# Four tiles of squares, and another order of squares, copies and rotations, in the local layers

**Profiler page.** The page is one execution under the profiler, slowest core; times in us unless marked ns, Lnnn a source line. Parts: engine busy times, 40 slices in busy tenths (PEclk is TensorE's granted clock), DMA queues, the critical chain, the costliest instruction groups (busy, mean ns, idle before and its releaser), DMA issues. The chain is left out here.

```text
span 6542.7 us, 220416 instructions
## 1 busy us (share of the span) xinstructions
PE 5829.0 (89%) x79014; PEld 4221.1 (65%) x79014; DVE 4579.2 (70%) x12490; ACT 3879.8 (59%) x9762; POOL 2929.2 (45%) x4451
## 2 busy tenths in 40 slices
PE   6999969999988888888888888888888888598997
PEld 5777657776665666666666666666666666466665
DVE  5777457776667777777777777777777777488288
ACT  4777547773235666666666666666666666365365
POOL 0000010000006777777777777777777777230220
PEclk9999979999999999999999999999999999799899
DMA  1000101110013333333343334334333433110310
GB/s 36 30 30 32 39 14 34 35 34 14 10 47 95 99 89 92 105 92 89 85 112 89 88 94 106 89 89 106 89 89 89 109 92 85 31 35 26 88 32 24
DMA packets 297461, 435.51 MB, mean 67 GB/s; under 512 B 56750, under 2 KB 139966, under 8 KB 296318
## 3 DMA queue, kind: packets, MB, share of 16 engines
q1 hardware_dynamic: 280958, 405.64, 23.5%
q0 software_dynamic: 7936, 24.28, 1.2%
q10 hardware_dynamic: 8448, 4.20, 0.2%
HBM read 256.81 MB, written 111.28 MB: 56 GB/s over the span
## 5 line engine op out<-in xcount | busy, mean ns | idle before, releaser
L854 POOL TENSOR_TENSOR l_rot<-l_rot,l_by_sin 128x512 f32<-128x512 f32 x768 | 960.8, 1272 | 261.1 <-DVE l_by_sin L1275 260.5
L1271 DVE TENSOR_TENSOR l_rot<-bank,l_cos 128x512 f32<-128x512 f32 x768 | 522.0, 680 | 691.2 <-ACT l_squares L1135 684.2
L875 POOL TENSOR_TENSOR l_rot<-l_rot,l_norms 128x512 f32<-128x512 f32 x768 | 776.5, 1042 | 43.2 <-POOL l_norms L870 42.9
L947 PE MATMUL bank<-ident,l_rot 128*128 128x128 f32 x3072 | 453.4, 281 | 369.4 <-ACT l_v_rows L1141 367.6
L933 PE MATMUL bank<-w_w,l_x 128*128 (+1 forms) x1536 | 755.3, 614 | 9.8 <-DVE l_by_sin L1275 2.0
L947 PEld LDWEIGHTS bank<-ident,l_rot 128*128 128x128 f32 x3072 | 332.0, 141 | 489.0 <-issue 409.7
L1135 ACT ACTIVATE l_squares<-bank 128x512 f32<-128x512 f32 x768 | 463.8, 604 | 290.8 <-DVE l_square_sums L1282 246.0
L380 POOL DMA_DIRECT2D a_w<-in_a x23 | 13.1, 568 | 1327.5 <-PE bank L452 1204.3
L514 ACT ACTIVATE a_probs<-bank,a_neg_max 128x256 f32<-128x256 f32 x792 | 364.4, 472 | 274.4 <-DVE a_neg_max L572 274.4
L1275 DVE TENSOR_TENSOR l_by_sin<-bank,l_sin 128x512 f32<-128x512 f32 x768 | 522.8, 681 | 4.2 <-POOL l_rot L854 4.2
L882 POOL TENSOR_TENSOR l_probs<-l_probs,l_inverse 128x512 f32<-128x512 f32 x384 | 396.4, 1043 | 270.5 <-DVE l_inverse L1311 270.5
(11 more groups left out here) (280 smaller groups left out, 13756.8 us busy)
## 6 DMA issues: line engine op xcount, KB each, us to landing
l_v<-l_values SPq DMA_DIRECT2D x768, 256.0 KB, 4.6
l_values<-l_v_rows SPq DMA_DIRECT2D x192, 512.0 KB, 2.8
a_x<-normed_t SPq DMA_DIRECT2D x320, 128.0 KB, 2.0
l_stage_rows<-inner SPq DMA_DIRECT2D x98, 128.0 KB, 4.5
w_w<-in_w SPq DMA_DIRECT2D x6, 2048.0 KB, 10.2
l_shifted_half<-inner SPq DMA_DIRECT2D x98, 63.5 KB
f_w<-in_f SPq DMA_DIRECT2D x9, 514.5 KB, 3.3
a_w<-in_a POOLq DMA_DIRECT2D x18, 256.0 KB, 2.9
```

What stands on the lines that cost most here:

```text
L854: nc.gpsimd.tensor_tensor(rot[s][n][:], rot[s][n][:], by_sin[n % 2][:], ALU.add).then_inc(summed, 1)
L875: nc.gpsimd.tensor_tensor(mine, mine, along(norms[s][:, 8 * n:8 * n + 8], HD), ALU.mult)\
L947: last = nc.tensor.transpose(t_p[i][:, tile_of(n)], rot[s][2 * a + i][:, tile_of(n)], core.ident[:])
L1271: nc.vector.tensor_tensor(rot[s][2 * a + i][:], rows_p[i][:], cos[:, i, :], ALU.mult)
```

**Timings so far.**

- time before, median of 3 (lowest to highest): 6545.95 us (6543.94 to 6549.68)
- time of the profiled execution: 6544.37 us
- its span: 6542.7 us
- PE busy: 5829.0 us (89%)
- DVE busy: 4579.2 us (70%)
- ACT busy: 3879.8 us (59%)
- POOL busy: 2929.2 us (45%)

**Reference program.**

```python
def attn_layer(x, Wqkv, qs, ksc, Wo):
    qkv = x @ Wqkv
    q, k, v = jnp.split(qkv, 3, -1)
    ...
    q = l2norm(q) * qs
    k = l2norm(k) * ksc
    ...
    q = q * cos * scale + rotate_half(q) * sin * scale
    inv = 1.0 / scale
    k = k * cos * inv + rotate_half(k) * sin * inv
    out = local_attention(q, k, v)      # windows of 32, each also sees the window before it
    out = out.transpose(0, 2, 1, 3).reshape(b, n, INNER)
    return out @ Wo
...
for i in range(DEPTH):                  # DEPTH = 6
    x = attn_layer(shift_tokens(x), Wqkv[i], q_scale[i], k_scale[i], Wo[i]) + x
    x = ffn_layer(shift_tokens(x), ln_g[i], ln_b[i], W1[i], b1[i], W2[i], b2[i]) + x
```

**Modification.** The squares get four tiles, one for each tile of rows in a half, in place of two. The semaphore that a square waits for moves from the sums of the same half to those of the half before. ScalarE does both squares of `a` = 1 ahead of the two copies of the values, with the second square and, in the second half, the copy of the next input between. VectorE rotates the tiles of `a` = 1 right after the sums of the probabilities, and sums all four tiles of squares after that; in the second half the adding of the feed-forward's output and the row statistics stand between. Three constants of GpSimd, before of 32 columns each, are read as one column by broadcast.

```diff
@@ -666,12 +666,14 @@
         v_dram = [nc.dram_tensor(f"{name}_values{o}", (W + SEQ, QUAD), F32, kind="Internal").ap() for o in range(2)]
         scales, tables = sb("scales", [P, 2, QUAD]), [sb(n, [P, 2, QUAD]) for n in ("cos", "sin")]
         cos, sin = tables
-        squares = [sb(f"squares{i}", [P, QUAD]) for i in range(2)]
+        squares = [sb(f"squares{i}", [P, QUAD]) for i in range(4)]
         by_sin = [sb(f"by_sin{i}", [P, QUAD]) for i in range(2)]
         rot = [[sb(f"rot{i}_{n}", [P, QUAD]) for n in range(4)] for i in range(2)]
         square_sums = sb("square_sums", [P, 32])
         minus_x = [sb(f"minus_x{i}", [P, 32]) for i in range(2)]
-        step, twice, three, forty_thirds, eighty = (sb(n, [P, 32]) for n in ("step", "twice", "three", "forty_thirds", "eighty"))
+        step, twice = (sb(n, [P, 32]) for n in ("step", "twice"))
+        constants = sb("constants", [P, 3])
+        three, forty_thirds, eighty = (constants[:, n:n + 1] for n in range(3))
         ident_half, mask_half = sb("ident_half", [P, P], BF16), sb("mask_half", [P, QUAD], BF16)
         norms = [sb(f"norms{i}", [P, 32]) for i in range(2)]
         qk = [sb(f"qk{o}", [P, 2, 4, W + SEQ]) for o in range(2)]
@@ -859,14 +861,14 @@
                     pool.wait_ge(guessed, 2 * u + 2)
                     link(nc.gpsimd.tensor_tensor(step[:], guess[:], guess[:], ALU.mult))
                     link(nc.gpsimd.tensor_tensor(step[:], step[:], minus_x[s][:], ALU.mult))
-                    link(nc.gpsimd.tensor_tensor(step[:], step[:], three[:], ALU.add))
+                    link(nc.gpsimd.tensor_tensor(step[:], step[:], three.to_broadcast([P, 32]), ALU.add))
                     link(nc.gpsimd.tensor_tensor(guess[:], step[:], guess[:], ALU.mult))
 
                     link(nc.gpsimd.tensor_tensor(step[:], guess[:], guess[:], ALU.mult))
                     link(nc.gpsimd.tensor_tensor(step[:], step[:], minus_x[s][:], ALU.mult))
-                    link(nc.gpsimd.tensor_tensor(twice[:], step[:], forty_thirds[:], ALU.add))
+                    link(nc.gpsimd.tensor_tensor(twice[:], step[:], forty_thirds.to_broadcast([P, 32]), ALU.add))
                     link(nc.gpsimd.tensor_tensor(twice[:], twice[:], step[:], ALU.mult))
-                    link(nc.gpsimd.tensor_tensor(twice[:], twice[:], eighty[:], ALU.add))
+                    link(nc.gpsimd.tensor_tensor(twice[:], twice[:], eighty.to_broadcast([P, 32]), ALU.add))
                     link(nc.gpsimd.tensor_tensor(guess[:], twice[:], guess[:], ALU.mult))
                     pool.wait_ge(newton, 10 * (u + 1))
                     for n in range(4):
@@ -1131,8 +1133,8 @@
                 def square(u, a, i):
                     n = 4 * u + 2 * a + i
                     act.wait_ge(rows_filled, n + 1)
-                    reached(act, reduced, n - 1)
-                    nc.scalar.activation(squares[i][:], rows_p[i][:], ACT.Square).then_inc(squared, 1)
+                    reached(act, reduced, n - 3)
+                    nc.scalar.activation(squares[2 * a + i][:], rows_p[i][:], ACT.Square).then_inc(squared, 1)
 
                 def move_v(u, i, fill):
                     act.wait_ge(t_filled[i], 2 * (fill + 1))
@@ -1223,14 +1225,14 @@
                             square(h + 2, 0, 1)
                         exps(h, 0)
                         if not last:
-                            move_v(h + 2, 0, fill)
+                            square(h + 2, 1, 0)
                         exps(h, 1)
                         if not last:
                             if o == 1:
                                 move_x(g + 2, f_fill(g) + 2)
-                            square(h + 2, 1, 0)
+                            square(h + 2, 1, 1)
+                            move_v(h + 2, 0, fill)
                             move_v(h + 2, 1, fill)
-                            square(h + 2, 1, 1)
                         more = o == 0 or not last
                         if o == 0:
                             normalise_rows(g)
@@ -1279,8 +1281,9 @@
                         reached(dve, guessed, 2 * u)
                     for i in range(2):
                         n = 2 * a + i
+                        dve.wait_ge(squared, 4 * u + n + 1)
                         nc.vector.tensor_reduce(square_sums[:, 8 * n:8 * n + 8],
-                                                squares[i][:].rearrange("p (h d) -> p h d", d=HD), AX, ALU.add)\
+                                                squares[n][:].rearrange("p (h d) -> p h d", d=HD), AX, ALU.add)\
                             .then_inc(reduced, 1)
 
                 def guess_factors(u, s):
@@ -1369,7 +1372,7 @@
                     nc.vector.memset(eps[:], EPS)
                     nc.vector.memset(minus_one[:], -1.0)
                     for constant, value in ((three, 3.0), (forty_thirds, 40.0 / 3), (eighty, 80.0)):
-                        nc.vector.memset(constant[:], value)
+                        nc.vector.memset(constant, value)
                     for o in range(2):
                         nc.vector.memset(qk[o][:, :, :, 0:W], 0.0)
                     dve.sem_inc(added, 1)
@@ -1398,12 +1401,12 @@
                             hide_rows(g)
                         invert_sums(h, 1)
                         if not last:
-                            sum_squares(h + 2, 0)
+                            rotate(h + 2, o, 1)
                         if o == 1:
                             add_ffn(g)
                             row_stats(g + 1)
                         if not last:
-                            rotate(h + 2, o, 1)
+                            sum_squares(h + 2, 0)
                             sum_squares(h + 2, 1)
                             guess_factors(h + 2, o)
                         if o == 0:
```

**Outcome.** Run time went down by 3.9%.

| | before | after |
|---|---|---|
| time, median (lowest to highest) | 6547.4 us (6543.94 to 6549.68), 4 runs | 6288.12 us (6287.1 to 6288.74), 4 runs |
| span of the profiled execution | 6542.7 us | 6285.5 us |
| PE busy | 5829.0 us (89%) | 5840.4 us (93%) |
| DVE busy | 4579.2 us (70%) | 4644.1 us (74%) |
| ACT busy | 3879.8 us (59%) | 3891.2 us (62%) |

The ratio is 0.9605, with a 95% interval of 0.9593 to 0.9617: the kernel became faster by 259 us, which is 2.73 us for each of the 95 passes that carry the new order. The mean granted clock of TensorE is 0.973 in both, and TensorE's busy time is the same within 0.2%: work was not taken away, gaps were. In the local layers alone, from 2700 to 5300 us, TensorE was busy for 2310.75 of 2600 us before (89%) and for 2495.68 after (96%).

What follows compares the result with a forecast made beforehand. TensorE was taken to bound the local layers' pass, gapless but for its wait for ScalarE's copy of the values. Gains of 2.2 and 0.5 less 0.3 give 2.4 us, times 95 is 228 us: 6318 us, between 6260 and 6400.

Steps and rivals of the forecast that it cites:

- The path and the repeating pass: Local layers: one pass of two halves repeats every 37.57 us, 95 times, bounded by TensorE with one kind of wait.
- The first half, 2.2 us: First eight heads of a pass: ScalarE's second copy of the values ends near 4009.0 instead of 4011.25, 2.2 us gained.
- The second half, an estimated 0.5 us: Second eight heads of a pass: the copy of the next input stands between the squares; estimated gain 0.5 us.
- The 0.3 us taken back for GpSimd: Second half: GpSimd's chain starts about 1.5 us later, its weighting ends just about when TensorE asks; 0.3 us lost.
- The way to a slower kernel: Each pass: GpSimd costs 1.5 us, first copy 0.4 per half, second copy gains 1.3; 6640 us, chance of slower 0.04.
- VectorE's own work stays the same: VectorE in the local layers: the same work, only in another order.

**Why the prediction was right, and which term was off.**

**The main cause.** Before, ScalarE's square of the second pair of tiles stood until VectorE had summed what its tile held, and the copy of the values, for which TensorE waited, stood behind it in ScalarE's list. Two more tiles of squares take that standing still away. With the tiles alone (and the three constants, which were not run apart), and both orders of work as before, the kernel took 6289.68 us, against 6288.12 with the whole change and 6546.02 without; TensorE's waits for the copy fell from 2.62 + 1.25 to 0.93 + 0.29 us a pass. The new orders on ScalarE and VectorE, which the change's title names beside the tiles, bring nothing that can be told from the spread of the runs.

**The path and the repeating pass: right.** The prediction took the time as 95 passes of 37.57 us on TensorE, open only at one wait. Measured, the pass read in the trace takes 34.78 us, 2.79 less. Times 95 that is 265 us, and 259 were measured, 2.73 a pass; that the passes differ a little was not looked into. TensorE's busy share from 2700 to 5300 us rose from 89% to 96%.

**The first half, 2.2 us: right.** It was worked out from the starts of ScalarE's run of exp, squares and copies, taken as 0.50 us apart. The stretch from the first exp to the turn of the probabilities went from 7.97 to 5.67 us, 2.30 less. The starts were 0.48 to 0.52 us apart while one instruction shows 0.58 to 0.62. The Trainium skill (ScalarE: Activation LUTs, What ACT_TABLE_LOAD costs) says that ScalarE's instructions one behind another overlap by about 93 ns; the trace agrees, with 0.10 us. Adding up the lengths in place of the starts would have made the run of six half a microsecond too long, and the forecast gain that much too small (five times 0.10, an estimate). The first copy of the values came 0.45 us later behind the exp than before, as forecast, and that did not show.

**The second half, an estimated 0.5 us: right.** The same stretch there went from 5.86 to 5.24 us, 0.62 less. The copy of the next input, and an exp that waits for VectorE's shifted scores, keep ScalarE from closing up as it does in the first half.

**The 0.3 us taken back for GpSimd: the term that was wrong.** The prediction said that the row statistics start about 1.5 us later, that this brings GpSimd's weighting just to the point where TensorE asks for it, and took 0.3 us a pass off for that. The path through GpSimd is as it said, the delay is a little smaller, and the cost is not there. Against the kernel with VectorE's order alone put back, the statistics start 1.2 us later behind the exp of the second half (7.20 for 6.01 us). From them GpSimd runs nearly without a gap to the weighting in the next first half, and that still ends some 0.6 us before it is wanted; with the old order it is 1.5 us. With four extra operations there, about 1.3 us, the kernel took 6357.45 us, 69 us longer or 0.73 us a pass: 0.6 us were free. And with VectorE's order alone put back, and so the statistics early again, it took 6282.87 us, 5 us less than the whole change and not the 28 us less that 0.3 us a pass would be. "Just about" had been turned into a cost without being worked out; the sum without it, 2.7 times 95, is 257 us, and 259 were measured.

**The way to a slower kernel.** It had the later statistics cost all of their 1.5 us, the later first copy another 0.4 in each half, and the second copy bring only 1.3. None of it showed: the delay of the statistics spent slack of GpSimd and stopped 0.6 us short of the path, and the first copy's lateness went under in the wait for the second. In the second half that lateness was 2.3 us and not 0.4, as both squares and the copy of the next input now stand ahead (the copy starts 3.25 us behind the exp there, 0.98 before); even so the half became 0.62 us shorter. That the limit is near is shown by the run with 1.3 us more on GpSimd, of which more than half reached the total.

**"VectorE's own work stays the same": wrong, at no cost.** VectorE's busy time grew by 65 us; the last section shows where, and the trace shows nobody who waited for it.

**What was not tested.** What bounds the 34.78 us of a pass was not gone into beyond this: TensorE is busy for 96% of the time. TensorE's remaining waits for the copies are 0.44 + 0.63 us a pass; whether the difference of about 5 us between the two orders on VectorE is real stays open, and so does what the three constants are worth by themselves.

**What to carry to other kernels.**

An engine that works through a fixed list passes every wait on to all that stands behind it. Look for an instruction that stands idle for another engine while a third engine waits for something further down the same list. Giving the waiting instruction its own buffer removes the wait, while moving the late one ahead of it only picks who waits next (here that brought 93 us of the 259, with a new wait of 1.4 us one step further on).

Work out a run of small instructions from the distance of their starts, not from their lengths. And before a side chain is given a cost, compute when it ends and when its result is wanted: between them is slack that has to be spent first, and a few dummy operations measure it.

**What the hardware showed that was not expected.**

VectorE's second small operation of the guess (L1295 after, 128x32) takes 0.18 us when it runs by itself. In the new order it meets GpSimd's additions in the second half of a pass. The timeline of after:

```profile
4028.50 2.50 POOL L856 TENSOR_TENSOR l_rot<-l_rot,l_by_sin 128x512 f32<-128x512 f32 x2
4029.47 0.34 DVE L1293 TENSOR_SCALAR l_minus_x<-l_square_sums 128x32 f32<-128x32 f32 x1
...
4029.84 1.20 DVE L1295 TENSOR_SCALAR l_norms<-l_minus_x 128x32 int32<-128x32 int32 x1
```

It took 1.20 us and ended at 4031.04, as GpSimd's second addition ended (4031.00). All instances of the line in the kernel after (count, shortest/median/longest in ns, first and last start):

```profile
L1295 DVE TENSOR_SCALAR l_norms<-l_minus_x x192: 181/183/1205, 1992.8 to 5320.6; 128x32 int32<-128x32 int32 x192
```

and with VectorE's order alone put back:

```profile
L1295 DVE TENSOR_SCALAR l_norms<-l_minus_x x192: 180/181/184, 1994.5 to 5319.2; 128x32 int32<-128x32 int32 x192
```

From 2300 to 5200 us the line was busy for 114.55 us in 167 instances after, and for 30.32 us in 167 with the old order. With GpSimd later by 1.3 us it is the small operation ahead of it that meets an addition, in the first half: it took 0.93 us and ended at 4051.65, GpSimd's addition at 4051.61.

```profile
4049.11 2.50 POOL L856 TENSOR_TENSOR l_rot<-l_rot,l_by_sin 128x512 f32<-128x512 f32 x2
4050.72 0.93 DVE L1299 TENSOR_SCALAR l_minus_x<-l_square_sums 128x32 f32<-128x32 f32 x1
```

VectorE's products that read a bank of PSUM took 681 ns before and after, also where GpSimd ran beside them, as at 4023.33 after, next to the weighting from 4022.12 to 4024.16.

The Trainium skill (SBUF — State Buffer, SBUF: two separate sides) describes one pair of ports that GpSimd shares with VectorE operations in a two-port mode or with two inputs in SBUF, and says that whichever starts first holds it for its whole instruction. That the small operations end with GpSimd's additions fits this; in which mode they ran no run here shows.

By the trace it cost nothing: GpSimd, which waits for the result, was itself busy until 4031.00, and its next operation began at 4031.12.
